# Moving the residual addition ahead of the quantising of the last chunk in the FP4 feed-forward stage of an audio tower

### What does this kernel compute?

```python
def fp4_quant_dequant(x):                       # BLOCK = 16
    xb = x.reshape(shape[:-1] + (shape[-1] // BLOCK, BLOCK))
    scale = jnp.max(jnp.abs(xb), axis=-1, keepdims=True) / 6.0
    scale = jnp.maximum(scale, jnp.float32(1e-12))
    xn = xb / scale
    idx = jnp.searchsorted(_MID, jnp.abs(xn))
    q = _GRID[idx] * jnp.sign(xn) * scale
    return q.reshape(shape)

def fp4_linear(x, w):
    return jnp.einsum('bsk,nk->bsn', fp4_quant_dequant(x), fp4_quant_dequant(w))

gate = fp4_linear(x, w_gate)                    # 256 -> 704
y = fp4_linear(x, w_up)                         # 256 -> 704
h = jax.nn.silu(gate) * y
return fp4_linear(h, w_down)                    # 704 -> 256

# in the tower
h = h + _L2_ffn_ref(_layernorm(h, axis=-1), L2_ffn_w_gate, L2_ffn_w_up, L2_ffn_w_down)
h = h + _L3_attn_ref(_layernorm(h, axis=-1), ...)
```

### Which lines change?

The `join` of a step is moved from the end of the step to the place right behind the step's `sums` or `ratios` (steps 0 to 10) or, in steps 11 to 15, right behind its `product` if there is one. It so stands ahead of the ratios and sums of the last two groups (steps 10 and 11), of the quantising of chunk 3, of `bring(2)`, of `store_rows`, of the statistics and of the normalising for the next stage. `X_QUANTISED` goes from 4 to 5: PE turns chunk 3 at step 5 in place of 4, DVE stores it at step 5, ACT makes its high part at step 6 and DVE its low part (`bring(3)`) at step 7, where it was 4, 4, 5 and 6.

```diff
-X_QUANTISED = 4
+X_QUANTISED = 5
...
                             sums(2 + k // 2)
                         else:
                             ratios(2 + (k + 1) // 2)
+                    join(*divmod(k, G))
                     if k in (NGROUP - 6, NGROUP - 5):
                         j = len(F2_JOBS) - 2 + k - (NGROUP - 6)
                         ratios(j)
...
                         statistics(k // G - 1)
                     if k == NGROUP - 3:
                         next_norm(UNROLL - 1)
-                    join(*divmod(k, G))
                 slots.emptied(v, ("y", UNROLL - 1, G - 1))
                 statistics(UNROLL - 1)
```

### What did one profiled run look like?

The page is one execution under the profiler, slowest core; times in us unless marked ns, Lnnn a source line. Parts: engine busy times, 40 slices in busy tenths (PEclk is TensorE's granted clock), DMA queues, the critical chain, the costliest instruction groups (busy, mean ns, idle before and its releaser), DMA issues. The chain is left out here.

```text
span 1181.5 us, 22400 instructions
## 1 busy us (share of the span) xinstructions
PE 1068.8 (90%) x9414; PEld 864.3 (73%) x9414; DVE 806.7 (68%) x1521; ACT 473.6 (40%) x757; POOL 199.1 (17%) x169
## 2 busy tenths in 40 slices
PE   5899989989899999999999999779798998669997
PEld 4688866767655659789697887668656676559997
DVE  6877767867677754427556369978958776657674
ACT  3565553475322223214031241112118665435664
POOL 1101111300510010000000003434530101411111
PEclk9899999989999999999999999889998998779999
DMA  8760004000000000000000000000012000439992
GB/s 289 248 218 2 2 19 203 1 1 1 1 1 1 1 1 1 2 1 2 1 2 1 1 2 7 38 1 1 1 44 100 2 2 14 148 102 344 343 345 108
DMA packets 29077, 76.81 MB, mean 65 GB/s; under 512 B 5411, under 2 KB 22116, under 8 KB 23346
## 3 DMA queue, kind: packets, MB, share of 16 engines
q1 hardware_dynamic: 26274, 72.32, 16.8%
q0 software_dynamic: 2704, 3.06, 0.8%
HBM read 57.93 MB, written 18.40 MB: 65 GB/s over the span
## 5 line engine op out<-in xcount | busy, mean ns | idle before, releaser
L767 POOL TENSOR_TENSOR var_eps<-moments,c_eps 92x4 f32<-92x4 f32 x27 | 7.1, 264 | 556.5 <-DVE mean L1976 556.4
L1438 PE MATMUL ps<-work,w2a 128*128 128x368 f32 x256 | 80.3, 473 | 3.6 <-issue 3.6
L1479 PE MATMUL ps<-wf,work 128*92 128x256 f32 x192 | 54.7, 433 | 22.5 <-DVE h L2588 19.8
L1438 PEld LDWEIGHTS ps<-work,w2a 128*128 128x128 f32 x256 | 48.3, 190 | 33.6 <-issue 4.2
L1479 PEld LDWEIGHTS ps<-wf,work 128*92 128x92 f32 x192 | 32.2, 179 | 40.7 <-issue 27.9
L1044 PE MATMUL ps<-ident,work 92*92 92x92 f32 x512 | 52.0, 255 | 11.0 <-ACT work L1629 5.5
L1629 ACT ACTIVATE work<-work 92x736 f32<-92x736 f32 x64 | 52.3, 819 | 19.5 <-DVE work L2165 19.1
L1662 ACT COPY work<-ps 92x736 f32<-92x736 f32 x64 | 46.9, 770 | 31.7 <-PE ps L1044 31.3
L1044 PEld LDWEIGHTS ps<-ident,work 92*92 92x92 f32 x512 | 44.5, 131 | 20.3 <-issue 11.3
L1985 DVE TENSOR_TENSOR h<-h,ps 92x1024 f32<-92x1024 f32 x19 | 23.1, 1215 | 47.9 <-PE ps L1450 24.2
L1279 PE MATMUL ps<-xT,wf 128*128 128x368 f32 x144 | 52.1, 506 | 0.0
(11 more groups left out here) (356 smaller groups left out, 2777.0 us busy)
## 6 DMA issues: line engine op xcount, KB each, us to landing
w2a<-in_W SPq DMA_DIRECT2D x18, 1024.0 KB, 7.2
sorted_x<-zrow SPq DMA_DIRECT2D x108, 130.0 KB, 2.5
w<-in_W SPq DMA_DIRECT2D x10, 1024.0 KB, 6.9
wf<-in_W SPq DMA_DIRECT2D x10, 1024.0 KB, 7.4
w2a<-in_w2a SPq DMA_DIRECT2D x1, 4096.0 KB, 12.3
w2a<-in_w SPq DMA_DIRECT2D x2, 1280.0 KB, 5.1
work<-sorted_x SPq DMA_DIRECT2D x19, 130.0 KB, 5.7
wf<-in_wf SPq DMA_DIRECT2D x1, 2316.5 KB
```

Source lines behind the costliest of these rows:

```text
L1438: last = pe.matmul(pb[:, m, 0:CH], wt[:, j, m * P:(m + 1) * P], a2_uv[:, b, j, :], start=(b == 0 and j == 0), stop=(b == 1 and j == 7))
L1479: last = pe.matmul(pb[0:T, 0, 0:D], f2_hT[0:n, ib, :], q_down[0:n, ib, :], start=(ib == 0), stop=(ib == I2B - 1))
```

### What were the times without the change?

| | before |
|---|---|
| median of 3 runs | 1182.14 us (1181.54 to 1190.79) |
| the profiled execution | 1183.27 us |
| its span in the trace | 1181.5 us |
| PE busy in the span | 1068.8 us (90%) |
| DVE busy in the span | 806.7 us (68%) |
| ACT busy in the span | 473.6 us (40%) |
| POOL busy in the span | 199.1 us (17%) |
| PE busy, 750 to 760 us | 4.72 of 10 us |
| PE busy, 780 to 790 us | 5.13 of 10 us |
| PE busy, 850 to 860 us | 6.30 of 10 us |
| DVE busy, the same three | 9.72, 9.69 and 9.48 of 10 us |

### Did it help?

Run time went down by 1.1%.

| | before | after |
|---|---|---|
| median of 4 runs, side by side | 1181.84 us (1180.71 to 1190.79) | 1171.22 us (1166.99 to 1171.89) |
| ratio to before, 95% interval | | 0.9891 (0.9844 to 0.9938) |
| the profiled execution | 1183.27 us | 1171.89 us |
| its span | 1181.5 us | 1170.1 us |
| DVE waits for PE ahead of `product`, 740 to 880 us | 13.7 us | 6.9 us |

The changed kernel is 10.6 us, about 1.1%, faster. Measured a second time beside other runs of the kernel before it took 1167.97 us (ratio 0.9877, 0.9860 to 0.9893).

A forecast was written before the change was run, and what follows sets the result against it. DVE and PE were taken to bound the kernel in turn, each making the other wait. Gains of 6.5 + 4.4 = 10.9 us gave 1171.3 us, between 1167.5 and 1177.0 us.

The forecast's parts named there:

- the first term: Up to product 10, DVE's waits of 3.34 and 4.05 us go, less 1.4 us for the later turning: 6.5 us gained.
- First half: From the early steps to product 10: 7.4 us of waits and about half a us gained, 1.4 lost, 6.5 us net.
- The later turning: From product 9 to 10, group 10's up product waits for the turned tile's slot: 9.1 us for about 7.8, 1.4 lost.
- The last steps: Around groups 10 to 15, down product 11 runs meanwhile and PE comes out one product further, worth 4.4 us.
- The following stages should carry the whole: Behind the last product, the next stages start on PE at once and keep the whole gain, 10.9 us.
- The slower case: PE waits at group 10 and for the late low part at group 12, clock falling: 1185 us; slower by over 1%: 0.04.

### Why the prediction came out right, and which of its terms did not

The forecast was 1171.3 us against a measured 1171.22: 6.5 us gained in the first half of the stage and 4.4 us at its end, 10.9 in all. The direction, the range and, in the trace of that measurement, the first term held. The closeness of the total is luck: the gain at the end of the stage was 8.4 us and not 4.4, and in the traced run 3.95 us were lost again in the stage behind it, which I had at nothing. One of the four runs of that measurement took 1166.99 us, and a second measurement gave 1167.97 us, 3.3 us below the forecast.

**The main cause.** DVE works in the order written, and in steps 0, 2 and 10 it held back a 0.4 us addition, on which PE waits for a PSUM slot, behind about 8.5 us of quantising or the ratios and sums of the group that comes last but one. PE stood idle 7.17, 6.08 and 6.36 us, and then DVE waited for PE. The wait in step 2, in the timeline of PE of the kernel before:

```profile
784.87 5.63 PE L1479 MATMUL ps<-wf,work 128*92 128x256 f32 x12 [6.08 <-DVE h L2588]
```

With the addition first, PE's waits for it fell from 19.8 to 5.4 us in the stage. That the gain is the earlier addition's and not that of the later turning of chunk 3 is shown by two runs: the early addition alone took 1167.39 us against 1182.88; the later turning alone took 1184.80. (In the following, "product n" is DVE's multiplication of gate by up for group n, and "down product n" is PE's product of group n with the down weights, whose result the addition takes.)

**First half, forecast 6.5 us: right in mechanism, and in size within what the clock gives or takes.** The forecast took away two waits of DVE of 3.34 and 4.05 us and half a us of a late join, and set 1.4 us of a new wait against them. From product 4 to product 10 the first trace of the changed kernel is 6.7 us shorter than that of the kernel before (55.25 against 61.91). The two distances that held the waits shrank by 8.1 us (products 5 to 6 from 10.02 to 6.60, products 7 to 8 from 10.43 to 5.76), and that from product 9 to 10 grew by 1.5 (7.67 to 9.19). With the early addition in steps 0 to 9 alone the kernel took 1176.12 us, 6.8 less than before. Four traces have both the early addition in these steps and the later turning: the gain is 6.7 us in one and 5.2 to 5.4 us in the three others, with the same work. So 6.5 us was met in one trace of four, and the difference is TensorE's clock in a single product. The timeline of PE, down product 4, in the second trace of the changed kernel:

```profile
785.65 4.45 PE L1479 MATMUL ps<-wf,work 128*92 128x256 f32 x12 [2.89 <-DVE h L2588]
```

In the first trace the same product behind the same wait of 2.89 us took 2.96 us:

```profile
786.92 2.96 PE L1479 MATMUL ps<-wf,work 128*92 128x256 f32 x12 [2.89 <-DVE h L2588]
```

**The later turning, forecast to cost about 1.4 us by a slot: right in mechanism and nearly in size.** From product 9 to product 10 I had 9.1 us in place of 7.8, and the trace has 9.19 (794.46 to 803.65). (9.1 less 7.8 is 1.3; the sum used 1.4.) PE waits for the store in the midst of group 10's gate and up. The timeline of PE of the changed kernel:

```profile
799.81 0.48 PE L933 MATMUL ps<-work_rounded,xT_low 128*92 128x352 f32 x2
801.38 0.56 PE L933 MATMUL ps<-work_rounded,xT_rounded 128*92 128x352 f32 x2 [1.09 <-DVEq L2488]
```

With the early addition alone the distance is 7.22 us, less than the 7.8 that I had put, and no such wait stands there; but 0.6 us reappear ahead, where PE then turns the tile before group 9's gate and up (product 8 to 9 takes 9.86 us, against 9.25 in the second trace of the changed kernel). The net cost is 1.0 us, by which the time from product 4 to product 10 grew when only the turning was moved in the kernel before (61.91 to 62.90). With the early addition it is 1.2 us (55.38 to 56.59), between two traces in both of which PE ran slowly behind its wait at step 4. In whole times it isn't separable: 1167.97 us with the later turning and 1167.39 without, ratios 0.9877 and 0.9868 with overlapping intervals.

**The last steps, forecast 4.4 us: the step that failed by size.** I had written that when DVE is through with its last quantising "PE comes out of it one product further". It comes out two down products further. Before, DVE's last sums and the addition behind them ended at 859.78 us (859.37 plus 0.41), and down product 12 was the next to start (860.15). The timeline of DVE of the kernel before:

```profile
859.37 0.41 DVE L2588 TENSOR_TENSOR h<-h,ps 92x256 f32<-92x256 f32 x1
```

In the changed kernel they end at 852.90 (852.49 plus 0.41), and the next is down product 14 (853.04). At 4.43 us a down product that is 8.9 us, less 0.5 for short new waits. I had taken it that each down product waits for the addition of the one before it, as in the middle of the stage. By the order of slots in the program, a step takes two slots and not four from step 12 on, as there are no gate and up results any more: down product 12 takes the slot that group 15's gate result has left, and the slots of 13 and 14 were last used two down products earlier. The changed kernel starts down product 12 at 843.97 us, while the addition of group 11 comes at 846.39:

```profile
845.59 0.88 DVE L2514 TENSOR_TENSOR work<-work,ps 92x704 f32<-92x704 f32 x1
846.39 0.41 DVE L2588 TENSOR_TENSOR h<-h,ps 92x256 f32<-92x256 f32 x1
...
852.49 0.41 DVE L2588 TENSOR_TENSOR h<-h,ps 92x256 f32<-92x256 f32 x1
```

Only down product 14 waits, for the addition at 852.49 (that of group 12). Before, down product 12 waited for no addition but came behind down product 11, which was held up and then took 5.63 us where others take 2.99. By these rows 2.6 of the 8.4 us are that slow product, an estimate that no run separates; I had set its 5.63 us beside the wait and given them no term. Measured: 8.4 us, in the changed kernel (65.74 against 57.36 us from product 10 to the next stage) and again in the kernel with the early addition in steps 10 to 15 alone (57.31 us), which took 1174.41 us.

**"The following stages should carry the whole": failed in the traced run, by 3.95 us, and it is TensorE's clock.** The next stage starts 15.35 us earlier but the span is only 11.4 us shorter. PE does the same there in both. It waits twice for the softmax, and behind these waits the clock falls to the lower of its two levels (1.2 GHz). The timelines of PE, before and then after:

```profile
888.97 1.06 PE L1044 MATMUL ps<-ident,work 92*92 92x92 f32 x8 [1.56 <-ACT work L1629]
890.75 1.46 PE L1044 MATMUL ps<-ident,work 92*92 92x92 f32 x8 [0.72 <-ACT work L1629]
...
873.62 0.84 PE L1044 MATMUL ps<-ident,work 92*92 92x92 f32 x8 [1.56 <-ACT work L1629]
875.40 1.46 PE L1044 MATMUL ps<-ident,work 92*92 92x92 f32 x8 [0.95 <-ACT work L1629]
```

In the kernel before the clock was back after about 7 us, in the changed one after about 14 us, and there it fell once more at 932 us. The timeline of PE after, in the slow stretch:

```profile
881.11 1.45 PE L1056 MATMUL ps<-work,w2a 92*32 92x92 f32 x32
882.49 1.49 PE L903 MATMUL ps<-ident,xhat 92*128 92x92 f32 x8
```

The same two groups before, at full clock:

```profile
896.39 0.84 PE L1056 MATMUL ps<-work,w2a 92*32 92x92 f32 x32
897.16 0.85 PE L903 MATMUL ps<-ident,xhat 92*128 92x92 f32 x8
```

The distance between the traces shrinks from 15.35 to 12.85 us inside the first of these stretches and from 12.85 to 11.41 us inside the second, and nowhere else. The changed kernel traced again lost nothing of the kind (304.90 us from the next stage on, against 309.09, and 305.14 before) and its median was 1167.97 us. With small products of the identity filling PE's two waits the granted clock stayed at 1.00 there, where in all seven traces without them it was 0.62 to 0.91 over 18 us; but the kernel took 1169.18 us, no less than without them. The Trainium skill, page "TensorE: Matmul & The Clock Gate", section "What's actually happening", says that a gate passes half or all of the clock pulses "based on how busy the PE has been recently", and that its monitor runs freely and doesn't restart with the kernel, so that the same kernel can meet it in another phase. By that rule filling the waits should keep the clock up, and the trace agrees (1.00 against 0.62 and 0.81). That the phase is what made the two traces of one kernel differ fits the spread, but no run here sets the phase.

**The slower case**, in which the moved slot makes PE wait at group 10 and again at group 12, came in its first half only, with the 1.09 us above. In the changed kernel DVE makes the low part of chunk 3 (L2505) from 811.67 to 812.58 us, and PE starts gate and up of group 12 at 813.93 without a wait for it.

### What carries over to other kernels?

In an engine's in-order list, put the short instruction that gives a buffer back to the limiting engine ahead of the long ones, and count its worth at both ends: the wait of the one engine comes back as a wait of the other. Before counting how far an engine can run ahead at the end of a stage, write out which slot each unit takes there: the rotation changes when some kinds of unit run out. With gains of about 1% and a gated clock, look at the granted clock of the stages behind the change before naming a cost, as a few us come and go there between runs of one kernel.

### What did the runs show of the hardware that was not expected?

- PE's clock fell in the next stage behind waits none of which was longer than 1.56 us, in a stretch of which PE was busy 15 of 18 us. It stayed low for about 14 us in one execution, where it fell a second time at 932 us, and for about 7 us in another of the same program: 4.2 us from the start of that stage to the end (309.09 against 304.90).
- In the feed-forward stage a wait of 2.89 us was followed by a product of 2.96 us in one execution and 4.45 us in another. Idle time ahead of a product doesn't by itself tell its clock.
- One float32 product of 92 columns counts as two matmuls in the trace (22 written, 44 recorded), about 0.09 us each.
